# Attention's PSUM banks laid out anew: single-bank exponentials in a ring of three, maxima reduced two banks at a time in a ring of four

## The chip, the cores and the metric

The kernel runs on one core of a Trainium2 chip. The metric is the device time of one execution in microseconds (us). The kernel before took 2843.19 us, the median of three runs (2843.05 to 2844.39). Five engines work side by side, each on an instruction list of its own: TensorE (PE in the profile, its weight loads PEld), VectorE (DVE), ScalarE (ACT), GpSimd (POOL) and SyncE (SP), which issues DMAs. They wait for each other through semaphores. TensorE writes its results to PSUM, which here is one tensor `bank` of eight banks, each 128 partitions by 512 float32.

## The reference, cut to what matters

A small language-model tower over 2048 tokens of width 192: token embedding, two selective-scan blocks, a third with 64 states, then a feed-forward block with attention in which each of four experts takes half of the tokens. What the change touches is the attention of 12 heads of width 16 over 2048 positions:

```python
qkv = x_qkv.reshape(B, N, 3, NUM_HEADS, HEAD_DIM).transpose(2, 0, 3, 1, 4)
q, k, v = (qkv[0], qkv[1], qkv[2])
scale = HEAD_DIM ** (-0.5)
attn = jax.nn.softmax(jnp.einsum('bhqd,bhkd->bhqk', q, k) * scale, axis=-1)
x_attn = jnp.einsum('bhqk,bhkd->bhqd', attn, v)
x_mlp = jax.nn.gelu(x_mlp, approximate=False)
```

## The kernel before, in words

Everything up to about 2061 us of the span (embedding, the three scan blocks, routing, projections) is outside the change. Attention then works in 12 steps: three groups of four heads (`NG`, `HG`), and within a group four chunks of 512 queries (`NC`). A step has 16 turns, one per tile of 128 keys (`KT`).

Queries and keys are stored in `q_stack` and `k_stack` as stacks of 96 rows of bfloat16 parts, with three more rows for the negated maximum of each query. Two things are computed from them.

- Scores for the exponential (`attn_pe`, L1346 to L1369): per turn and head one matmul of 128 keys by 512 queries, into banks 0 to 3. They come in two halves of two heads. ScalarE (`attn_act`, L726 to L733) takes the exponential of a half, two banks, in one instruction of 128x1024. A half's matmuls wait (`f_p`) until the exponential of the same half in the turn before is done.
- Maxima of the step ahead (`max_pe`, L1319 to L1330): 64 matmuls of 128 queries by 512 keys per step, four in each turn, in a ring of three banks, 5 to 7. VectorE (`max_dve`, L983 to L998) reduces each bank to one column of `max_part` in one instruction of 128x512. A matmul waits (`f_mred`) for the reduction three before it. At the step's end VectorE reduces the parts (L988), TensorE transposes them (`max_end`, L1332), VectorE makes three bfloat16 rows of them, and SP copies these by DMA into the query stack (`put_maxima`, L439). The next step's first score waits for them (`f_qrow`).

The value products (`values`, L1336) multiply the exponentials in `p_slot` with the values, four heads side by side in 32 columns each, and add up over the step's turns in bank 4. VectorE copies the result out (`take_o`, L1000). One column of ones in the values gives the sum of each softmax.

The order on TensorE in a turn is written out by hand: the scores of the first half, one maximum, the scores of the second half, one maximum, the value products of the turn before, two maxima. In the first turn of a step the first four maxima stand ahead, and there are no value products; in the last there are no maxima but the step's transpose. The 64 maxima of the first step (the opening) are computed before the first score, with the value rows (`value_rows`, L1308), in a ring of five banks from 0, between blocks of eight; the first eight value rows come ahead of them. The last step has no maxima ahead.

Behind attention come the MLP products (`fc1`, L1392) in banks 0 to 3, the softmax sums (`pick_sums`, bank 4) and their spreading (`spread_sums`, banks 5 to 7). GpSimd loads the next group's queries when a step's exponentials are done (L547 to L549).

Of the kernel before, what the change touches and what calls it, by code (L numbers as in the profile page):

```python
# [60 lines left out]
PAIRS = ((0, 0), (0, 1), (1, 0), (1, 1), (0, 2), (2, 0))  # L61
KR = len(PAIRS) * HD
SEARCH_BITS, SEARCH_ROUNDS = 5, 6
V_RING = 5
MAX_RING = 3


def build(nc, x, emb, norm_w, w_in, conv_w, conv_b, x_proj, dt_w, dt_b, a_log, d_skip, w_out, ffn, consts, out):


    with ExitStack() as ctx:
# [384 lines left out]
        def _(pool):  # L456
# [88 lines left out]
            load_k(pool, 1)  # L545
            for g in range(NG - 1):
                for c in range(NC):  # L547
                    pool.wait_ge(f_p, 2 * KT * (NC * g + c + 1) + P0)
                    load_q(pool, g + 1, c)  # L549
                if g + 2 < NG:  # L550
                    load_k(pool, g + 2)
# [3 lines left out]
        def _(act):  # L555
# [169 lines left out]

            def attn_act(step):  # L726
                for kt in range(KT):
                    for half in range(2):
                        act.wait_ge(f_st, (step * (2 * KT)) + (2 * kt + half + 1))

                        act.wait_ge(f_pv, step * KT + (kt - 1 + PV0))
                        act.activation(p_slot[:, 2 * (kt % 2) + half], bank[:, 2 * half:2 * half + 2, :],  # L732
                                       ACT.Exp).then_inc(f_p, 1)  # L733
            for g in range(NG):
                with act.Fori(0, NC) as c:
# [14 lines left out]
        def _(dve):  # L750
# [230 lines left out]
                                             ALU.mult, ALU.subtract).then_inc(f_qk_left, 1)  # L981

            def max_dve(step):  # L983
                for m in range(HG * 4 * 4):
                    dve.wait_ge(f_mscore, step * (HG * 4 * 4) + (m + 1))
                    dve.tensor_reduce(max_part[:, m // 4, m % 4:m % 4 + 1], bank[:, 5 + m % MAX_RING, :], AX_X, ALU.max).then_inc(f_mred, 1)  # L986
                dve.wait_ge(f_mred, (step + 1) * (HG * 4 * 4))
                dve.tensor_reduce(max_q[:], max_part[:], AX_X, ALU.max).then_inc(f_mx, 1)  # L988
                dve.wait_ge(f_mxt, step + 1)
                dve.wait_ge(f_qrow, step * 48)  # L990
                turned = bank[0:HG * 4, 7, 0:P]
                dve.tensor_scalar(max_row[:, 0, :], turned, -1.0, None, ALU.mult).then_inc(f_max_part, 1)
                dve.wait_ge(f_max_part, step * 3 + 2)
                dve.scalar_tensor_tensor(max_left, turned, -1.0, max_row[:, 0, :], ALU.mult, ALU.subtract).then_inc(f_max_part, 1)
                dve.wait_ge(f_max_part, step * 3 + 3)
                dve.tensor_copy(max_row[:, 1, :], max_left).then_inc(f_max_part, 1)
                dve.wait_ge(f_max_part, step * 3 + 4)
                dve.tensor_tensor(max_row[:, 2, :], max_left, max_row[:, 1, :], ALU.subtract).then_inc(f_mxrow, 1)  # L998

            def take_o(step, g, c):  # L1000
                dve.wait_ge(f_pv, (step + 1) * KT + PV0)
                dve.tensor_scalar(xa[:, g, bass.ds(c * CK, CK)], bank[:, 4, :], 1.0, None, ALU.mult).then_inc(f_attn, 1)
            max_dve(0)
            for t in range(4):
                dve.wait_ge(f_qk_store[t], 16 * len(PAIRS))
# [36 lines left out]
        def _(pe):  # L1042
# [276 lines left out]
            def max_pe(step, g, c, ms):  # L1319

                for m in ms:
                    head, qt, r = m // 16, m // 4 % 4, m % 4
                    if m < MAX_RING:
                        pe.wait_ge(f_mred, step * 64)
                        if m == 2:
                            pe.wait_ge(f_mxrow, step)
                    else:
                        pe.wait_ge(f_mred, step * 64 + (m + 1 - MAX_RING))
                    pe.matmul(bank[:, 5 + m % MAX_RING, :], q_stack[0:KR, q_cols(c, head, P, qt * P)],  # L1329
                              k_stack[g % 2][0:KR, head, r * CK:(r + 1) * CK], start=True, stop=True).then_inc(f_mscore, 1)  # L1330

            def max_end(step):  # L1332
# [2 lines left out]

            def values(step, g, kt):  # L1336

                pe.wait_ge(f_p, step * (2 * KT) + (2 * (kt + 1) + P0))
                if kt == 0:
                    pe.wait_ge(f_attn, step + O0)  # L1340
                for h in range(HG):
                    ins = pe.matmul(bank[32 * h:32 * h + 32, 4, :], v_sb[:, kt, HG * g + h, :], p_slot[:, 2 * (kt % 2) + h // 2, h % 2, :],  # L1342
                                    start=kt == 0, stop=kt == KT - 1, tile_position=(0, 32 * h), skip_group_check=True)
                ins.then_inc(f_pv, 1)

            def attn_pe(step, g, c, ahead):  # L1346

                for kt in range(KT):

                    ms = list(range(4 * kt + 4, 4 * kt + 8)) if kt < KT - 1 else []  # L1350
                    if kt == 0:
                        if ahead:
                            max_pe(step + 1, *ahead, range(4))
                        pe.wait_ge(f_qrow, (step + 1) * 48)
                    for half in range(2):
                        pe.wait_ge(f_p, step * (2 * KT) + (2 * kt + half - 1 + P0))
                        for h in range(2 * half, 2 * half + 2):
                            ins = pe.matmul(bank[:, h, :], k_stack[g % 2][0:KR + 3, h, kt * P:(kt + 1) * P],  # L1358
                                            q_stack[0:KR + 3, q_cols(c, h, CK)], start=True, stop=True)
                        ins.then_inc(f_st, 1)  # L1360
                        if ahead:
                            max_pe(step + 1, *ahead, ms[half:half + 1])
                    if ahead and kt == KT - 1:
                        max_end(step + 1)
                    if kt:
# [26 lines left out]
            def fc1(items):  # L1392

                for item in items:
                    f, c = item // NC, item % NC
                    if item >= 4:
                        pe.wait_ge(f_mlp, item - 3)
                    for i in range(2):
                        ins = pe.matmul(bn(item % 4), w1t[0:CH + i, i, f * P:(f + 1) * P], yw[0:CH + i, i, ck(c)],  # L1399
                                        start=i == 0, stop=i == 1)  # L1400
# [110 lines left out]
```

## Time and profile before

| | |
|---|---|
| median of three runs | 2843.19 us |
| the profiled execution's own time | 2850.3 us |
| its span | 2848.5 us |
| mean granted clock of TensorE | 0.931 |
| busy: TensorE, VectorE, ScalarE, GpSimd | 2453.9, 2236.8, 2040.8, 1538.4 us |
| exponentials (L732) | 384 of 128x1024, mean 1021 ns |
| reductions of the maxima (L986) | 768 of 128x512, mean 683 ns |

The span is the time from the first to the last instruction of the profiled execution; the execution's own time holds what lies around it. Busy times overlap, since the engines work side by side. The granted clock is the share of TensorE's full speed of 2.4 GHz; it stands at 1.00 or at 0.50 (1.2 GHz), and a value between is a mean over a stretch.

### The profile page before, as it was taken

What the parts mean: (1) busy time and instruction counts of PE and PEld (TensorE: products, weight loads), DVE (VectorE), ACT (ScalarE), POOL (GpSimd) and SP (SyncE); (2) the same over time, 40 slices, a digit from 0 to 9 for tenths busy, and PEclk for the clock granted to TensorE, in tenths of its full rate; (3) what the DMA queues carried; (4) which work ended last, traced back from release to release, by engine and by line L of the source; (5) the groups of instructions that cost most, each with busy time, mean ns of one, the idle gap of its engine ahead of it and who ended that gap; (6) DMA issues with size and microseconds to landing.
All of it is one profiled execution on the core that took longest, in us unless ns stands there. A gap on an engine that the chain in (4) does not pass through costs nothing.

```text
span 2848.5 us, 42774 instructions
## 1 busy us (share of the span) xinstructions
PE 2453.9 (86%) x11674; PEld 1064.9 (37%) x11674; DVE 2236.8 (79%) x2608; ACT 2040.8 (72%) x3299; POOL 1538.4 (54%) x845
## 2 busy tenths in 40 slices
PE   5888988888899788888888888885599989999998
PEld 2244433444433444444444444433232222222233
DVE  4689966799955899999999999957288778888422
ACT  1799955899826999999999999932226556666720
POOL 2289951599902899999999999934300000000000
PEclk9799998899998999999999999995769999999999
DMA  3212100322002111211211111120320010000000
GB/s 54 58 51 68 46 19 0 94 58 59 31 0 55 50 37 37 59 35 37 59 35 35 37 37 36 35 52 0 113 87 6 12 29 12 6 7 0 1 0 22
DMA packets 64881, 104.53 MB, mean 37 GB/s; under 512 B 15852, under 2 KB 23023, under 8 KB 64688
## 3 DMA queue, kind: packets, MB, share of 16 engines
q1 hardware_dynamic: 62320, 95.47, 12.1%
q0 software_dynamic: 2464, 7.87, 1.3%
q8 instruction: 48, 0.79, 0.1%
q14 instruction: 49, 0.40, 0.0%
HBM read 77.20 MB, written 16.52 MB: 33 GB/s over the span
## 4 chain that ended last, share of the span: by engine, by line
PE 48%; ACT 22%; DVE 13%; issue 12%; DMA 3%; SPq 1%; ACTq 1%; DVEq 1%; POOL 0%; POOLq 0%
ACT region L647 12%; PE bank L1212 8%; ACT weights L671 7%; DVE region L902 7%; PE bank L1329 7%; PE bank L1196 6%; PE bank L1358 5%; PE bank L1342 5%; PE bank L1108 3%; PE bank L1229 2%; PE bank L1448 2%; PE bank L1399 1%; PE bank L1141 1%; DVE region L827 1%; DMA spare<-c_row 1%
## 5 line engine op out<-in xcount | busy, mean ns | idle before, releaser
L498 POOL TENSOR_TENSOR region<-region,c_row 128x1024 f32<-128x1024 f32 x576 | 1249.2, 2205 | 52.1 <-DVE region L902 50.7
L902 DVE TENSOR_TENSOR_SCAN region<-weights,state,bank 128x512 f32<-128x512 f32 x864 | 1028.6, 1260 | 23.2 <-PE bank L1212 21.1
L647 ACT ACTIVATE region<-scratch,spare 128x384 f32<-128x384 f32 x1344 | 794.6, 607 | 11.6 <-PE bank L1212 10.5
L1212 PE MATMUL bank<-ident,region 128*128 128x128 f32 x4608 | 641.6, 283 | 157.3 <-ACT region L647 146.9
L1212 PEld LDWEIGHTS bank<-ident,region 128*128 128x128 f32 x4608 | 502.6, 143 | 641.3 <-DVE region L902 474.9
L1196 PE MATMUL bank<-region,fold 128*64 128x512 f32 x2304 | 632.7, 629 | 30.9 <-DVE region L868 26.5
L986 DVE TENSOR_REDUCE max_part<-bank 128x1 f32<-128x512 f32 x768 | 478.3, 683 | 129.4 <-PE bank L1329 128.9
L732 ACT ACTIVATE scratch<-bank 128x1024 f32<-128x1024 f32 x384 | 372.9, 1021 | 230.3 <-PE bank L1358 230.1
L671 ACT ACTIVATE weights<-scratch,a 128x512 f32<-128x512 f32 x576 | 410.5, 713 | 11.4 <-DVE region L902 11.0
L671 ACT ACTIVATE weights<-spare,a 128x512 f32<-128x512 f32 x576 | 412.4, 716 | 3.4 <-DVE region L902 3.3
L902 DVE TENSOR_TENSOR_SCAN region<-weights,bank 128x512 f32<-128x512 f32 x288 | 328.3, 1202 | 30.0 <-PE bank L1212 22.0
L329 POOL DMA_DIRECT2D spare<-qk_parts x8 | 5.5, 681 | 417.8 <-ACT scratch L732 417.8
L1329 PE MATMUL bank<-region,spare 96*128 96x512 bf16 x512 | 192.6, 424 | 38.3 <-DMA spare<-qk_parts 33.6
L1342 PE MATMUL bank<-scratch,region 128*32 128x512 f32 x1536 | 205.1, 611 | 0.4 <-ACT scratch L732 0.4
L1358 PE MATMUL bank<-spare,region 99*128 (+1 forms) x512 | 158.1, 396 | 13.5 <-DMA spare<-c_row 11.7
L1196 PEld LDWEIGHTS bank<-region,fold 128*64 128x64 f32 x2304 | 115.7, 136 | 142.6 <-issue 91.6
L478 POOL TENSOR_TENSOR region<-scratch,spare 128x384 f32<-128x384 f32 x192 | 162.4, 847 | 4.3 <-ACT scratch L640 4.0
L466 POOL TENSOR_TENSOR region<-region,scratch 128x1536 f32<-128x1536 f32 x6 | 20.5, 3440 | 260.8 <-ACT scratch L589 260.8
L1108 PE MATMUL bank<-region,weights 96*128 96x512 f32 x288 | 140.8, 650 | 0.0
L1329 PEld LDWEIGHTS bank<-region,spare 96*128 (+1 forms) x512 | 43.3, 101 | 190.0 <-DVE max_part L986 115.4
L1329 PE MATMUL bank<-scratch,spare 96*128 96x512 bf16 x256 | 90.6, 401 | 5.9 <-DMA spare<-qk_parts 3.5
L1108 PEld LDWEIGHTS bank<-region,weights 96*128 96x128 f32 x288 | 59.7, 210 | 84.2 <-issue 82.4
(200 smaller groups left out, 1787.5 us busy)
## 6 DMA issues: line engine op xcount, KB each, us to landing
c_row<-c_rows SPq DMA_DIRECT2D x384, 128.0 KB, 2.8
spare<-region SPq DMA_DIRECT2D x12, 384.0 KB, 6.3
scratch<-region SPq DMA_DIRECT2D x12, 384.0 KB, 6.8
delta_rows<-region SPq DMA_DIRECT2D x6, 768.0 KB, 4.1
spare<-delta_rows SPq DMA_DIRECT2D x6, 768.0 KB, 8.1
scratch<-delta_rows SPq DMA_DIRECT2D x6, 768.0 KB, 8.3
qk_parts<-scratch SPq DMA_DIRECT2D x12, 384.0 KB
qk_parts<-region SPq DMA_DIRECT2D x12, 384.0 KB
```

The source lines that it names most:

```text
L498: pool.tensor_tensor(group[:, :, 0:CK], group[:, :, 1:CK + 1], c_row[:, i, :].unsqueeze(1).broadcast_to([P, 2, CK]), ALU.mult).then_inc(s_ ...
L647: act.activation(bu_t[:, i, b, :, m, :], dtu_t[:, 4 * c + b], ACT.Copy, scale=b_t[:, bass.ds(s * 2 + ((4 * c + b) * n + 2 * i + m), 1)]).t ...
L671: act.activation(a_slot[:, (UNITS * i + u_) % A_SLOTS, :], d_rep[c % 2][:, u_, :], ACT.Exp, scale=a_sb[k][:, u_, bass.ds(s + i, 1)]).then_ ...
L732: act.activation(p_slot[:, 2 * (kt % 2) + half], bank[:, 2 * half:2 * half + 2, :], ACT.Exp).then_inc(f_p, 1)
L902: dve.tensor_tensor_scan(h_slot[:, NJ * i + j, half, 1:CK + 1], a_slot[:, (UNITS * i + u_) % A_SLOTS, :], bn(BU_BANK + (UNITS * i + u_) % ...
L986: dve.tensor_reduce(max_part[:, m // 4, m % 4:m % 4 + 1], bank[:, 5 + m % MAX_RING, :], AX_X, ALU.max).then_inc(f_mred, 1)
L1108: ins = pe.matmul(bn(b), w_in_sb[:, i, m * P:(m + 1) * P], xn[:, i, ck(c)], start=i == 0, stop=i == 1)
L1196: ins = pe.matmul(bank[D64 * half:D64 * half + D64, j, :], fold[:], h_slot[:, NJ * i + j, half, 0:CK], start=first, stop=last, tile_positi ...
L1212: ins = pe.transpose(bank[:, BU_BANK + (UNITS * i + u_) % BU_BANKS, b * P:(b + 1) * P], bu_t[:, i, b, u_].rearrange("p n d -> p (n d)"), i ...
L1329: pe.matmul(bank[:, 5 + m % MAX_RING, :], q_stack[0:KR, q_cols(c, head, P, qt * P)], k_stack[g % 2][0:KR, head, r * CK:(r + 1) * CK], star ...
L1342: ins = pe.matmul(bank[32 * h:32 * h + 32, 4, :], v_sb[:, kt, HG * g + h, :], p_slot[:, 2 * (kt % 2) + h // 2, h % 2, :], start=kt == 0, s ...
L1358: ins = pe.matmul(bank[:, h, :], k_stack[g % 2][0:KR + 3, h, kt * P:(kt + 1) * P], q_stack[0:KR + 3, q_cols(c, h, CK)], start=True, stop=True)
```

## The change

The eight banks are given out anew, for attention alone. Scores for the exponential go through a ring of three single banks, 0 to 2: each head has an exponential of its own, of one bank (128x512), and each score matmul waits for the exponential three scores before it. The value products move from bank 4 to bank 3. The maxima go through four banks, 4 to 7, in two pairs: VectorE reduces a pair in one instruction of 2x512 columns to two columns of `max_part`, and only the first matmul of a pair waits, for the reduction two pairs before. `f_p` and `f_st` now count four to a turn and `f_mred` 32 to a step, so GpSimd's wait before a load of queries counts by four as well. The value rows' ring shrinks from five banks to three. The fourth of the MLP products, which goes to bank 3, waits for the last output to be copied out. The order of the matmuls on TensorE is unchanged.

```diff
-V_RING = 5
-MAX_RING = 3
+V_RING = 3
+ST_RING = 3
+MAX_BANKS = (4, 5, 6, 7)
...
-                    pool.wait_ge(f_p, 2 * KT * (NC * g + c + 1) + P0)
+                    pool.wait_ge(f_p, HG * KT * (NC * g + c + 1) + P0)
...
-                    for half in range(2):
-                        act.wait_ge(f_st, (step * (2 * KT)) + (2 * kt + half + 1))
+                    for h in range(HG):
+                        act.wait_ge(f_st, (step * (HG * KT)) + (HG * kt + h + 1))
 
                         act.wait_ge(f_pv, step * KT + (kt - 1 + PV0))
-                        act.activation(p_slot[:, 2 * (kt % 2) + half], bank[:, 2 * half:2 * half + 2, :],
+                        act.activation(p_slot[:, 2 * (kt % 2) + h // 2, h % 2, :], bank[:, (HG * kt + h) % ST_RING, :],
                                        ACT.Exp).then_inc(f_p, 1)
...
-                for m in range(HG * 4 * 4):
-                    dve.wait_ge(f_mscore, step * (HG * 4 * 4) + (m + 1))
-                    dve.tensor_reduce(max_part[:, m // 4, m % 4:m % 4 + 1], bank[:, 5 + m % MAX_RING, :], AX_X, ALU.max).then_inc(f_mred, 1)
+                for m in range(HG * 4 * 2):
+                    dve.wait_ge(f_mscore, step * (HG * 4 * 4) + (2 * m + 2))
+                    pair = bank[:, 6:8, :] if m % 2 else bank[:, 4:6, :]
+                    dve.tensor_reduce(max_part[:, m // 2, 2 * (m % 2):2 * (m % 2) + 2], pair, AX_X, ALU.max).then_inc(f_mred, 1)
...
-                    if m < MAX_RING:
-                        pe.wait_ge(f_mred, step * 64)
+                    if m == 0 or m == 2:
+                        pe.wait_ge(f_mred, step * 32)
                         if m == 2:
                             pe.wait_ge(f_mxrow, step)
-                    else:
-                        pe.wait_ge(f_mred, step * 64 + (m + 1 - MAX_RING))
-                    pe.matmul(bank[:, 5 + m % MAX_RING, :], q_stack[0:KR, q_cols(c, head, P, qt * P)],
+                    elif m % 2 == 0:
+                        pe.wait_ge(f_mred, step * 32 + (m // 2 - 1))
+                    pe.matmul(bank[:, MAX_BANKS[m % 4], :], q_stack[0:KR, q_cols(c, head, P, qt * P)],
...
-                    for half in range(2):
-                        pe.wait_ge(f_p, step * (2 * KT) + (2 * kt + half - 1 + P0))
-                        for h in range(2 * half, 2 * half + 2):
-                            ins = pe.matmul(bank[:, h, :], k_stack[g % 2][0:KR + 3, h, kt * P:(kt + 1) * P],
-                                            q_stack[0:KR + 3, q_cols(c, h, CK)], start=True, stop=True)
-                        ins.then_inc(f_st, 1)
-                        if ahead:
-                            max_pe(step + 1, *ahead, ms[half:half + 1])
+                    for h in range(HG):
+                        m = HG * kt + h
+                        pe.wait_ge(f_p, step * (HG * KT) + (max(m + 1 - ST_RING, 0) + P0))
+                        pe.matmul(bank[:, m % ST_RING, :], k_stack[g % 2][0:KR + 3, h, kt * P:(kt + 1) * P],
+                                  q_stack[0:KR + 3, q_cols(c, h, CK)], start=True, stop=True).then_inc(f_st, 1)
+                        if ahead and h % 2:
+                            max_pe(step + 1, *ahead, ms[h // 2:h // 2 + 1])
...
                     if item >= 4:
                         pe.wait_ge(f_mlp, item - 3)
+                    elif item == 3:
+                        pe.wait_ge(f_attn, NG * NC + O0)
```

## Rows read from the trace of the kernel before

**Rows 1.** Stretch of one step: busy us and count by engine, clock, DMA, GB/s.
```profile
2210.00:2260.00 50.00, 47.52 (x257) 13.96 (x257) 41.22 (x70) 31.12 (x32) 0.68 (x1) 0.97 0.02 5
```

**Rows 2.** Chain of waits in mid-step: start us, us, what; five pieces between.
```profile
2242.76 0.99 PE bank L1342 x8
...
2245.60 0.99 PE bank L1342 x8
```

**Rows 3.** Timeline of a turn: start, us, engine, line, operation, count, idle and releaser.
```profile
2249.79 2.48 DVE L986 TENSOR_REDUCE max_part<-bank 128x1 f32<-128x512 f32 x4 [0.35 <-PE bank L1329]
...
2252.20 0.60 PE L1329 MATMUL bank<-region,spare 96*128 96x512 bf16 x2
...
2252.63 2.48 DVE L986 TENSOR_REDUCE max_part<-bank 128x1 f32<-128x512 f32 x4 [0.36 <-PE bank L1329]
2252.64 0.60 PE L1358 MATMUL bank<-spare,region 99*128 x2
...
2253.30 0.60 PE L1358 MATMUL bank<-spare,region 99*128 x2
2253.36 1.94 ACT L732 ACTIVATE scratch<-bank 128x1024 f32<-128x1024 f32 x2 [0.90 <-PE bank L1358]
...
2253.73 0.38 PE L1329 MATMUL bank<-region,spare 96*128 96x512 bf16 x1
...
2254.04 1.06 PE L1342 MATMUL bank<-scratch,region 128*32 128x512 f32 x8
```

**Rows 4.** Groups of instructions by shape, whole span: busy us, mean ns; idle before.
```profile
L732 ACT ACTIVATE scratch<-bank 128x1024 f32<-128x1024 f32 x384 | 372.9, 1021 | 230.3 <-PE bank L1358 230.1
L620 ACT ACTIVATE region<-bank,vec_sb 128x512 f32<-128x512 f32 x36 | 24.5, 682 | 17.6 <-PE bank L1157 12.8 <-PE bank L1159 4.7
...
L741 ACT ACTIVATE region<-bank 128x512 f32<-128x512 f32 x24 | 14.3, 597 | 41.5 <-PE bank L1399 41.5
...
L789 DVE SCALAR_TENSOR_TENSOR region<-bank,resid 96x1024 f32<-96x1024 f32 x8 | 9.8, 1221 | 7.1 <-PE bank L1075 7.1
```

**Rows 5.** Timeline of the last step, the one without maxima.
```profile
2673.91 1.94 ACT L732 ACTIVATE scratch<-bank 128x1024 f32<-128x1024 f32 x2 [4.48 <-PE bank L1358]
...
2674.99 1.95 PE L1358 MATMUL bank<-spare,region 99*128 99x512 bf16 x4 [0.77 <-ACT scratch L732]
...
2694.59 1.06 PE L1342 MATMUL bank<-scratch,region 128*32 128x512 f32 x8
...
2698.83 1.07 PE L1342 MATMUL bank<-scratch,region 128*32 128x512 f32 x8
```

**Rows 6.** Stretches at two steps' starts, TensorE: busy, clock, DMA, GB/s.
```profile
2264.00:2266.00 2.00, 2.00 (x6) 0.50 0.00 0
...
2577.00:2579.00 2.00, 2.00 (x10) 1.00 0.00 0
```

**Rows 7.** Timeline of a step's first turn at the lower clock.
```profile
2262.86 1.04 PE L1358 MATMUL bank<-spare,region 99*128 99x512 bf16 x2 [1.67 <-DMA spare<-c_row]
...
2264.11 1.06 PE L1358 MATMUL bank<-spare,region 99*128 99x512 bf16 x2
```

**Rows 8.** Timeline of a step's last maxima.
```profile
2255.04 0.61 PE L1329 MATMUL bank<-region,spare 96*128 96x512 bf16 x2
...
2255.47 1.29 DVE L986 TENSOR_REDUCE max_part<-bank 128x1 f32<-128x512 f32 x2 [0.35 <-PE bank L1329]
```

**Rows 9.** Timeline of the opening maxima, over one set of value rows.
```profile
2061.67 4.87 DVE L986 TENSOR_REDUCE max_part<-bank 128x1 f32<-128x512 f32 x8 [36.40 <-PE bank L1329]
...
2064.80 0.10 PEld L1329 LDWEIGHTS bank<-region,spare 96*128 96x128 bf16 x1 [0.50 <-DVE max_part L986]
...
2066.49 3.82 PE L1329 MATMUL bank<-region,spare 96*128 96x512 bf16 x7
...
2067.16 3.08 DVE L986 TENSOR_REDUCE max_part<-bank 128x1 f32<-128x512 f32 x5 [0.62 <-PE bank L1329]
```

**Rows 10.** The copy of a step's output: ns min/median/max, first and last start.
```profile
L1002 DVE TENSOR_SCALAR region<-bank x12: 691/692/693, 2158.3 to 2709.9; 128x512 f32 x9, 128x512 f32<-128x512 f32 x3
```

More of the change, by code:

```diff
@@ L983, in max_dve @@
             def max_dve(step):
-                for m in range(HG * 4 * 4):
-                    dve.wait_ge(f_mscore, step * (HG * 4 * 4) + (m + 1))
-                    dve.tensor_reduce(max_part[:, m // 4, m % 4:m % 4 + 1], bank[:, 5 + m % MAX_RING, :], AX_X, ALU.max).then_inc(f_mred, 1)
-                dve.wait_ge(f_mred, (step + 1) * (HG * 4 * 4))
+                for m in range(HG * 4 * 2):
+                    dve.wait_ge(f_mscore, step * (HG * 4 * 4) + (2 * m + 2))
+                    pair = bank[:, 6:8, :] if m % 2 else bank[:, 4:6, :]
+                    dve.tensor_reduce(max_part[:, m // 2, 2 * (m % 2):2 * (m % 2) + 2], pair, AX_X, ALU.max).then_inc(f_mred, 1)
+                dve.wait_ge(f_mred, (step + 1) * (HG * 4 * 2))
                 dve.tensor_reduce(max_q[:], max_part[:], AX_X, ALU.max).then_inc(f_mx, 1)
@@ L1001, in take_o @@
                 dve.wait_ge(f_pv, (step + 1) * KT + PV0)
-                dve.tensor_scalar(xa[:, g, bass.ds(c * CK, CK)], bank[:, 4, :], 1.0, None, ALU.mult).then_inc(f_attn, 1)
+                dve.tensor_scalar(xa[:, g, bass.ds(c * CK, CK)], bank[:, 3, :], 1.0, None, ALU.mult).then_inc(f_attn, 1)
             max_dve(0)
@@ L1336, in values @@
             def values(step, g, kt):
-                pe.wait_ge(f_p, step * (2 * KT) + (2 * (kt + 1) + P0))
+                pe.wait_ge(f_p, step * (HG * KT) + (HG * (kt + 1) + P0))
                 if kt == 0:
@@ L1341, in values @@
                 for h in range(HG):
-                    ins = pe.matmul(bank[32 * h:32 * h + 32, 4, :], v_sb[:, kt, HG * g + h, :], p_slot[:, 2 * (kt % 2) + h // 2, h % 2, :],
+                    ins = pe.matmul(bank[32 * h:32 * h + 32, 3, :], v_sb[:, kt, HG * g + h, :], p_slot[:, 2 * (kt % 2) + h // 2, h % 2, :],
                                     start=kt == 0, stop=kt == KT - 1, tile_position=(0, 32 * h), skip_group_check=True)
```

## The prediction

> **What bounds the kernel now.** The page's busy shares came first: TensorE leads VectorE and ScalarE, but shares mix stages, and the change lives only in the attention stage, about 2061 to 2710 us. So I went on to the stretches. In 2210 to 2260 us TensorE is busy 47.52 of 50 us, VectorE 41.22, ScalarE 31.12 [rows 1]. In the chain of waits the value products of two turns in a row (a turn is one of the sixteen key tiles of a step) begin at 2242.76 and 2245.60, 2.84 us apart, and the five pieces left out between them are all TensorE's matmuls [rows 2]. It goes on so for as long as a step lasts.
>
> The timeline of one turn says the same [rows 3]. VectorE reduces four banks in 2.48 us and idles 0.36 for TensorE; ScalarE does two exponentials in 1.94 and idles 0.90 for TensorE. Is a maximum's matmul ever held by its ring of three? The one at 2252.20 needs the second of the four reductions that begin at 2249.79. Four take 2.48 and two 1.29 [rows 3, 8], so they start 0.60 apart and one lasts 0.69: the second ended at 2251.08, 1.1 us early. TensorE is held by nothing. A cheaper reduction pays nothing there, and any new hold on TensorE is paid in full.
>
> **The new order, step by step.** TensorE's order within a turn stays S0 S1 M S2 S3 M, values, M M (S a score, M a maximum). New are the holds: a score now waits for the exponential three scores back. For S0, S1 and S2 that is one of the turn before, long done. For S3 it is S0's, of the same turn.
>
> How soon can that be done? S0 starts at 2252.64; S2 at 2253.30 and S3 0.60-0.38=0.22 later, 2253.52: S3 stands 0.88 behind S0. (0.38 is one matmul of the two in 0.60, spaced as the rest, 0.43 for two from 2253.30 to 2253.73.) The first exponential starts at 2253.36, 0.50 after the start of the last score it reads (2252.64+0.22) [rows 3]. A 128x512 pass from PSUM takes 597 ns; the 1024-wide exponential 1021 [rows 4], so a half costs more than half. From an exponential's end to the score it holds: 2673.91+1.02=2674.93 to 2674.99, 0.06, and in that row TensorE stands 0.77 us for just such a hold [rows 5]. Together 0.50+0.60+0.06=1.16 against 0.88: **S3 stands 0.28 us in every turn**, with the second M, the values and the next turn queued behind it. The turn becomes 3.12 us.
>
> Nothing takes it back. VectorE has two reductions a turn; the nearest double-width pass from PSUM takes 1221 ns [rows 4], with the overlap of 0.08 seen between single ones about 1.14 each. Counted from S0, the pair before the values is complete at 1.16+0.22+0.43=1.81, reduced by 3.03, and its banks are wanted at 3.12+0.44=3.56. The pair behind the values is complete at 3.34, reduced by 4.56, wanted at 5.8. ScalarE has four exponentials of 0.60, 2.4 in 3.12 us; their second wait, on values two turns back, is met long before. Its idle time is the cover for the narrower passes; without it they would cost 2.4-1.94=0.46 a turn.
>
> How many turns? Eleven of twelve steps also compute maxima for the step ahead. In the last turn of a step the hold lies under the wait for the last maximum, which leaves 11x15=165. In some first turns TensorE runs at the lower clock (granted 0.50, 1.2 GHz), in other steps at 1.00 [rows 6]. At 0.50, S0 starts at 2262.86, S2 at 2264.11 and S3 0.43 later, 1.68 behind S0 [rows 7]; a single matmul lasts 1.06-0.43=0.63, so S0's exponential is done at 0.63+0.12+0.60=1.35: no hold. Over all step starts some 15 turns are of this kind. 150x0.28=**42.0 us**.
>
> Bounds: if ScalarE frees the bank 0.10 before its recorded end (two of 1.02 take 1.94) the hold is 0.18, 27 us; if a pass costs as much as the dearest one of this width from PSUM, 682 ns [rows 4], it is 0.37, 55 us. I take the middle, since 597 is the plain form and S3's release was measured.
>
> End of a step. The last reduction now ends at 2255.47+1.29=2256.76 [rows 8]. The new last pair is complete at 2255.04+0.23+0.43=2255.70, plus 1.22 is 2256.92, 0.16 later, and the transpose, the small rows, the DMA to the query stack and the next step's first score follow it: 11x0.16=1.8 us (0 to 0.3 each). The last exponential ends 2.6 behind S0 (starts 0.50 apart) and not later than the two 1024-wide ones do now, so SP's and POOL's loads, which wait for it or for the maxima, are late by no more than that.
>
> The last step has no maxima. Its turns alternate between two lengths, 2698.83-2694.59=4.24 for two, 2.12 each [rows 5]. New: S3 at 1.16, values 0.31 behind (as 2253.73 to 2254.04), the next S0 0.99 behind those: 2.46. 13x0.34=4.4 us (3 to 6).
>
> The opening maxima run at the lower clock, in blocks of eight with value rows between; a block takes 2067.16-2061.67=5.49 us [rows 9]. In pairs, counted from a block's last maximum (2064.80): its pair is complete at 0.67; behind the value rows the next maximum starts at 1.69 (2066.49), its partner at 2.12, complete at 2.79; the second reduction starts at 3.93; the third needs the first's banks (free at 4.01) and 0.06+0.43+0.67 until its pair is there: 5.17; the fourth likewise 6.31. The block is 6.31-0.67=5.64, so 7x0.15=1.0 us. Bounds: minus 2 (32 at 1.14 against 64 at 0.60) to plus 2.
>
> Value rows in a ring of three: half of them lie in VectorE's and TensorE's long wait for the loads (36.40, rows 9), half come once a block. The new wait before item 3 of the MLP products: the last output's copy starts at 2709.9 and takes 0.69 [rows 10], when TensorE has three items to do first. Nothing for both; uncovered, under 1 us once.
>
> Sum 42.0+1.8+4.4+1.0=49.2 us. The profiled execution took 2850.3 (span 2848.5), so 2899.5 with the change; it lies 7.1 above the median of the timed runs, 2843.2, so I predict **2892 us**.
>
> The change also lets two more scores a turn raise a semaphore. The pair of maxima at 2252.20, whose first raises one, takes 0.60; the pair of scores at 2252.64, whose first raises none, takes 0.60 too [rows 3]: no price, and none is in the sum. The Trainium skill, page "TensorE: Matmul & The Clock Gate", section "The cost: per-tile semaphore tail", has such increments serialise at about 26 ns each; as an estimate that adds 2x0.026x192=10 us, 2902. The trace doesn't bear it out, and it is rival (c).
>
> **The rivals.**
> (a) Faster: VectorE sets the turn. It is busy 2.48 of 2.84 us and its idle 0.36 is just a handover; with TensorE and VectorE in such a closed loop the pairs make 2x1.14+0.36=2.64, 0.20 less, 176 turns, minus 35: 2808. It decides if the bank behind the values is what TensorE stands for, and if S3's hold fits in the slack. Against: that bank is free 1.1 us early. 5%.
> (b) No difference: S0's exponential is done when S3 comes up. That needs a pass in 0.88-0.56=0.32 us; no row is near. 1.8+1.0 remain: 2846. 4%.
> (c) The increments cost. The only longer gap behind one is 0.31 into the values, 0.09 above 0.22; if the three since the last gap share it, 0.03 each, two more a turn cost 0.06, 11 us: 2903. The rule of the Trainium skill named above would do this; the trace's equal spacings speak against it. 6%.
> (d) The gaps bring the lower clock into steady turns. Eight matmuls at 0.43 and values at twice 0.99 make 5.4, 2.3 more than 3.12; in a tenth of the turns 18x2.3=41 us: 2933. Against: the last step has a gap in every second turn and holds its clock. 4%.
> (e) ScalarE sets the turn: 3.12/4=0.78 per exponential needed, 0.60 recorded. 1%.
>
> **How the numbers follow.** Forecast 80%, (a) 5, (b) 4, (c) 6, (d) 4, (e) 1. Its own range is the hold's 27 to 55 with the small terms at 2 to 10: 29 to 65, of which the outer end is unlikely on both sides at once, 2870 to 2908. Reaching to (c) and a little below makes 2868 to 2912. A measurement of this kernel tells nothing under about 0.2%, 6 us, from no change: faster 5% by (a), same 5% by (b) and what lies near it, slower 90%.
>
> **What would show it.** Right: a steady turn of 3.12 us; once a turn TensorE stands before S3 and ScalarE's exponential releases it; exponentials near 600 ns, pair reductions near 1220; VectorE and ScalarE idle some 0.7 to 0.8 a turn, both for TensorE. Wrong: a turn of 2.84 with no stand (b), a shorter turn (a), scores 0.25 apart (c), a granted clock below 1.00 in mid-step (d).

## The result, and the profile after

The changed kernel takes 2910.3 us, the median of four runs (2906.38 to 2914.49), the kernel before 2843.79 (2843.05 to 2850.62) beside it. The ratio is 1.0214, 95% interval 1.0194 to 1.0234: slower by 66.5 us. The prediction was 2892, range 2868 to 2912. Two executions of the kernel before (4597.19 and 3944.96 us) and one of a variant (3847.14) in the experiments below were slow ones, and no median given there holds them. The profiled execution took 2909.93 us (span 2907.8), 59.6 more than the one of before.

First the timeline of the changed kernel over one steady turn (start us, duration us, engine, line; "x4" merges four in a row; in brackets the idle time before and who ended it).

```profile
2251.53 0.60 PE L1331 MATMUL bank<-region,spare 96*128 96x512 bf16 x2
...
2251.97 0.60 PE L1360 MATMUL bank<-spare,region 99*128 x2
2252.17 1.23 DVE L988 TENSOR_REDUCE max_part<-bank 128x2 f32<-128x1024 f32 x1 [0.31 <-PE bank L1331]
...
2252.41 0.38 PE L1331 MATMUL bank<-region,spare 96*128 96x512 bf16 x1
...
2252.47 2.06 ACT L733 ACTIVATE scratch<-bank 128x512 f32<-128x512 f32 x4 [1.06 <-PE bank L1360]
2252.63 0.89 PE L1360 MATMUL bank<-spare,region 99*128 x2
2253.12 0.10 PEld L1360 LDWEIGHTS bank<-spare,region 99*128 99x128 bf16 x1 [0.61 <-ACT scratch L733]
...
2253.35 0.38 PE L1331 MATMUL bank<-region,spare 96*128 96x512 bf16 x1
...
2253.66 1.06 PE L1344 MATMUL bank<-scratch,region 128*32 128x512 f32 x8
...
2254.66 0.61 PE L1331 MATMUL bank<-region,spare 96*128 96x512 bf16 x2
```

Read against [rows 3]. The turn starts at 2251.53 and again at 2254.66: 3.13 us where it was 2.84. The two last scores of a turn, S2 and S3, now take 0.89 instead of 0.60. The weight load of S3 begins at 2253.12, after 0.61 us without a load, and ScalarE's exponential ends the wait: S0 at 2251.97, its exponential at 2252.47, 0.50 later, over at 2253.07, S3 at 2253.12. That is 1.15 behind S0. VectorE still idles for TensorE, now twice a turn, and ScalarE 1.06 us once.

The chain of waits shows how the turn is made up now (start, duration, what).

```profile
2242.76 0.23 PE bank L1360
...
2243.09 0.60 ACT scratch L733
2243.70 0.05 issue
2243.74 0.39 PE bank L1360
2244.13 0.22 PE bank L1331
2244.35 0.99 PE bank L1344 x8
2245.34 0.54 PE bank L1331 x2
```

In [rows 2] the chain ran through TensorE alone. Now each turn has S0, an exponential, the hand-over and S3 in it, 3.12 us from 2242.76 to the like piece at 2245.88. S1, the maximum and S2 lie beside the exponential.

The groups that answer to [rows 4] (mean ns of one behind the comma, idle time of the engine before them):

```profile
L733 ACT ACTIVATE scratch<-bank 128x512 f32<-128x512 f32 x768 | 397.7, 603 | 262.0 <-PE bank L1360 260.8
...
L988 DVE TENSOR_REDUCE max_part<-bank 128x2 f32<-128x1024 f32 x384 | 466.6, 1224 | 194.1 <-PE bank L1331 193.9
```

Exponentials keep ScalarE busy 397.7 us, 25 more than before; it idles 262.0 for TensorE instead of 230.3. VectorE idles 194.1 for TensorE ahead of its 384 reductions, where it idled 129.4 ahead of the 768 of before. Both engines wait longer for the busiest one.

Where the 59.3 us between the spans lie, by where things begin in the two traces ("maximum" is the reduction to `max_q` at a step's end):

| stretch | before | after | difference |
|---|---|---|---|
| up to the first maximum of the opening | 2061.04 | 2062.81 | 1.8 |
| opening, first maximum to the step's maximum (L988 of before, L990) | 43.98 | 45.13 | 1.2 |
| 11 steps, from the maximum to the next step's first score | 72.1 | 70.6 | -1.5 |
| 11 steps, first score to first value products | 52.8 | 59.2 | 6.4 |
| 11 steps, first value products to the next maximum | 438.2 | 484.5 | 46.3 |
| last step, to the copy of its output | 41.8 | 47.0 | 5.2 |
| all behind it | 138.6 | 138.6 | 0.0 |

### The profile page after: what moved, and what is told of

It is laid out like the page before. It is cut to its first block, busy times and chain, and to the rows that moved or that the text cites. A ratio compares the mean times of both kernels' runs of the same rounds, so it can differ in the third digit from the quotient of the medians.

```text
span 2907.8 us, 43245 instructions
## 1 busy us (share of the span) xinstructions
PE 2488.4 (86%) x11674; PEld 1056.0 (36%) x11674; DVE 2226.7 (77%) x2224; ACT 2066.2 (71%) x3683; POOL 1538.5 (53%) x845
## 4 chain that ended last, share of the span: by engine, by line
PE 44%; ACT 25%; DVE 13%; issue 12%; DMA 2%; ACTq 1%; SPq 1%; DVEq 1%; POOL 1%; POOLq 0%
ACT region L648 12%; PE bank L1214 7%; ACT weights L672 7%; DVE region L903 7%; PE bank L1198 6%; PE bank L1344 5%; PE bank L1331 5%; PE bank L1360 4%; ACT scratch L733 3%; PE bank L1231 2%; PE bank L1110 2%; PE bank L1451 2%; PE bank L1402 1%; PE bank L1143 1%; DVE max_part L988 1%
## 5 line engine op out<-in xcount | busy, mean ns | idle before, releaser
L499 POOL TENSOR_TENSOR region<-region,c_row 128x1024 f32<-128x1024 f32 x576 | 1248.1, 2200 | 52.5 <-DVE region L903 51.2
L988 DVE TENSOR_REDUCE max_part<-bank 128x2 f32<-128x1024 f32 x384 | 466.6, 1224 | 194.1 <-PE bank L1331 193.9
L733 ACT ACTIVATE scratch<-bank 128x512 f32<-128x512 f32 x768 | 397.7, 603 | 262.0 <-PE bank L1360 260.8
L1360 PE MATMUL bank<-spare,region 99*128 (+1 forms) x512 | 179.9, 405 | 34.2 <-DMA spare<-c_row 16.2
L1360 PE MATMUL bank<-spare,scratch 99*128 (+1 forms) x256 | 91.0, 404 | 19.3 <-DMA spare<-c_row 11.9
L1360 PEld LDWEIGHTS bank<-spare,region 99*128 99x128 bf16 x512 | 50.0, 100 | 156.4 <-ACT scratch L733 90.6
```

The source lines that it names most:

```text
L499: pool.tensor_tensor(group[:, :, 0:CK], group[:, :, 1:CK + 1], c_row[:, i, :].unsqueeze(1).broadcast_to([P, 2, CK]), ALU.mult).then_inc(s_ ...
L733: act.activation(p_slot[:, 2 * (kt % 2) + h // 2, h % 2, :], bank[:, (HG * kt + h) % ST_RING, :], ACT.Exp).then_inc(f_p, 1)
L988: dve.tensor_reduce(max_part[:, m // 2, 2 * (m % 2):2 * (m % 2) + 2], pair, AX_X, ALU.max).then_inc(f_mred, 1)
L1360: pe.matmul(bank[:, m % ST_RING, :], k_stack[g % 2][0:KR + 3, h, kt * P:(kt + 1) * P], q_stack[0:KR + 3, q_cols(c, h, CK)], start=True, st ...
```

## The experiments

The runs below were made in three batches, each with runs of the kernel before beside it: 2852.44 us beside the first four, 2850.33 beside the next four, 2852.02 beside the last three. A difference from the kernel before is taken within its batch. The changed kernel ran in the first batch alone, so a difference from it in the other two rests on the kernel before having taken about the same in all three.

**The change again.** 

> The changed kernel once more, unchanged, as the anchor of this series. The hold theory (S3 waits 0.28 us for S0's exponential in each turn at full clock, 13 turns of 11 steps at the least) gives about 49 us over the kernel before; the first measurement gave 66 by medians and 59 by the two profiles. If the rest is a longer stay of TensorE's lower clock after the gap at each step's start, the difference lies again between 55 and 68 us and the steps differ among themselves, while a steady turn stays at 3.13. If it is a second fixed cost, every step costs the same.

Measured 2904.87 us (2903.11 to 2909.75) against 2852.44 before; ratio 1.0175 (1.0151 to 1.0199), 52.4 us, a little under the 55 to 68 expected. In its trace a steady turn is 3.13 us (value products at 2300.46 and 2303.59), and in ten of eleven steps the stretch between first value products and next maximum is 43.5 to 44.5 us, in the eleventh 45.1.

```profile
2300.46 1.06 PE L1344 MATMUL bank<-scratch,region 128*32 128x512 f32 x8
...
2303.59 1.07 PE L1344 MATMUL bank<-scratch,region 128*32 128x512 f32 x8
```

So the hold is a fixed cost, and what differs from step to step is mostly the start (4.2 to 6.3 us). Between the two measurements of the change the ratio itself differs, 1.0214 and 1.0175, with intervals that only just meet.

**Single-bank exponentials alone**, in a ring of four banks, with the maxima of before:

```diff
 # against the kernel before
-                        act.activation(p_slot[:, 2 * (kt % 2) + half], bank[:, 2 * half:2 * half + 2, :],
+                        act.activation(p_slot[:, 2 * (kt % 2) + h // 2, h % 2, :], bank[:, h, :],
...
+                    for h in range(HG):
+                        m = HG * kt + h
+                        pe.wait_ge(f_p, step * (HG * KT) + (max(m + 1 - HG, 0) + P0))
+                        pe.matmul(bank[:, h, :], k_stack[g % 2][0:KR + 3, h, kt * P:(kt + 1) * P],
+                                  q_stack[0:KR + 3, q_cols(c, h, CK)], start=True, stop=True).then_inc(f_st, 1)
```

> Single-bank exponentials alone: the kernel before, its maxima as they were, but each head's score has its own exponential and waits for the one four scores back (banks 0 to 3). Hold theory: the wait falls on a turn before, nothing is held, a turn takes 2.84 us, the kernel 2844 (2840 to 2848). Rival, the narrower passes cost by themselves (0.46 us of ScalarE per turn on the path) or the two more semaphore increments do: 2.90 to 3.1 us per turn, 2855 to 2900.

Measured 2850.4 us, ratio 0.9990 (0.9975 to 1.0005): no difference from the 2852.44 beside it. The 2840 to 2848 expected started from the faster runs of the first result. Its timeline:

```profile
2250.71 0.61 PE L1329 MATMUL bank<-region,spare 96*128 96x512 bf16 x2
...
2251.65 2.06 ACT L732 ACTIVATE scratch<-bank 128x512 f32<-128x512 f32 x4 [0.77 <-PE bank L1358]
...
2253.55 0.60 PE L1329 MATMUL bank<-region,spare 96*128 96x512 bf16 x2
```

The turn is 2.84 us, ScalarE takes 2.06 for four narrow passes and is idle for 0.77: their cover holds. Neither the narrower passes nor two more semaphore increments a turn cost anything. What is left of the change is the fourth score bank, taken away, and the maxima in pairs, which the next run tests.

**Single reductions in the new layout:**

```diff
 # against the changed kernel
-                for m in range(HG * 4 * 2):
-                    dve.wait_ge(f_mscore, step * (HG * 4 * 4) + (2 * m + 2))
...
+                for m in range(HG * 4 * 4):
+                    dve.wait_ge(f_mscore, step * (HG * 4 * 4) + (m + 1))
+                    dve.tensor_reduce(max_part[:, m // 4, m % 4:m % 4 + 1], bank[:, MAX_BANKS[m % 4], :], AX_X, ALU.max).then_inc(f_mred, 1)
...
+                    else:
+                        pe.wait_ge(f_mred, step * 64 + (m - 3))
```

> The changed kernel with VectorE reducing one bank at a time again, in the same four banks: each maximum waits for the reduction four before it. Hold theory: the reductions are off the path, the turn stays 3.13 us, the kernel stays within 4 us of the changed one, 2 less from the ends of the steps. Rival, the pair reduction itself holds TensorE (a pair has to be complete before it starts): 10 to 20 us faster than the changed kernel.

Measured 2899.12 us (2896.05 to 2909.56), ratio 1.0165 (1.0132 to 1.0197), against 1.0175 with pairs: the intervals overlap almost wholly. The 5.8 us between the medians are more than the 4 expected. In the steps the traces show hardly a difference: the last two scores begin at 2250.08 and 2253.20, a turn of 3.12, and the undisturbed stretch from first value products to the next maximum is 43.39 us against 43.55, the 0.16 a step at its end that the pair costs. The opening is another matter. From the first maximum's matmul to the step's maximum it takes 39.55 us here, against 45.04 and 45.14 in the two traces of the changed kernel and 43.98 before, since VectorE now goes through all 64 reductions without a break:

```profile
2060.66 38.90 DVE L987 TENSOR_REDUCE max_part<-bank 128x1 f32<-128x512 f32 x64 [36.44 <-PE bank L1330]
```

So the pairs cost nothing in a steady turn, but 5.5 us once, in the opening, against single reductions in the same four banks. That is about what lies between the medians.

**A dose of the hold**, `ST_RING = 2`:

> The changed kernel with the scores in a ring of two banks: a dose of the hold. S2 waits for S0's exponential (1.16 after S0 instead of 0.66), S3 for S1's (1.66 instead of 0.22 after S2), so a turn takes 2.84+0.78=3.62 us. 11x(13x0.78+0.15)=113, some 6 for turns at the lower clock, 12 in the last step, 1 in the opening: 132 over before, 2976 (2965 to 2990). Rival, the cost of the change is not the hold: less than 20 us over the changed kernel.

Measured 3005.9 us (3004.73 to 3006.93), ratio 1.0532 (1.0508 to 1.0556): 153.5 us over before, 132 were expected. A steady turn of its timeline:

```profile
2333.01 0.60 PE L1331 MATMUL bank<-scratch,spare 96*128 96x512 bf16 x2
...
2333.95 2.17 ACT L733 ACTIVATE scratch<-bank 128x512 f32<-128x512 f32 x4 [1.45 <-PE bank L1360]
...
2334.60 0.88 PE L1360 MATMUL bank<-spare,region 99*128 99x512 bf16 x2 [0.34 <-ACT scratch L733]
...
2336.63 0.60 PE L1331 MATMUL bank<-scratch,spare 96*128 96x512 bf16 x2
```

3.62 us, to the hundredth what the two holds give: S2 stands until 2334.60, S3 0.5 later (0.88 for two instead of 0.60). The hold's arithmetic is right for a second dose. The 22 us that are missing are not in the steady turn. First scores to first value products take 70.3 us over eleven steps instead of 52.8, where 6 more were expected and 17.5 came. The stretches behind them have 122.6 more instead of 113, and in six of the eleven they last 51.1 to 51.4 where 50.3 is the shortest. The last step takes 17.0 more instead of 12. The stretch from first score to first value products is 6.3 to 6.5 us long in all eleven steps; in the one from 2298.8 to 2305.0 us the granted clock is 0.50 throughout.

**The hold nearly taken away, by order alone.** The two maxima among the scores of a turn now stand together between S2 and S3 (S0 S1 S2 M M S3 in place of S0 S1 M S2 S3 M):

```diff
 # against the changed kernel
                     for h in range(HG):
                         m = HG * kt + h
+                        if ahead and h == 3:
+                            max_pe(step + 1, *ahead, ms[0:2])
...
-                        if ahead and h % 2:
-                            max_pe(step + 1, *ahead, ms[h // 2:h // 2 + 1])
```

> The changed kernel with one score moved: a turn issues S0 S1 S2 M M S3, values, M M, so that S3 comes up 1.10 us behind S0 instead of 0.88. Hold theory: of the hold of 0.28 some 0.06 stays, a steady turn takes 2.90 us instead of 3.13, and the kernel takes 16 to 20 us more than the kernel before (9 from the turns, 2 from the ends of the steps, 1 from the opening, 5 from the last step, which has no maxima to put ahead): 30 less than the changed kernel. Rival, the ring of three banks or the pair reductions cost in another way than by this hold: the turn stays above 3.0.

Measured 2872.1 us, ratio 1.0069 (1.0047 to 1.0090), 21.8 us over before, where 16 to 20 were expected, and 33 under the changed kernel. Its turn is 2.91 us, where 2.90 was worked out:

```profile
2302.04 1.07 PE L1344 MATMUL bank<-scratch,region 128*32 128x512 f32 x8
...
2304.63 0.39 PE L1362 MATMUL bank<-spare,region 99*128 99x512 bf16 x1
2304.95 1.06 PE L1344 MATMUL bank<-scratch,region 128*32 128x512 f32 x8
```

Banks, passes, pairs and semaphores are those of the change; three quarters of the turn's loss are gone with the order of three matmuls.

**S3 behind the values:**

```diff
 # against the changed kernel
+                    for h in range(3):
+                        score(h)
+                    if ahead:
+                        max_pe(step + 1, *ahead, ms[0:2])
                     if ahead and kt == KT - 1:
                         max_end(step + 1)
                     if kt:
                         values(step, g, kt - 1)
+                    score(3)
                     if ahead:
                         max_pe(step + 1, *ahead, ms[2:])
```

> The changed kernel with S3 behind the values: S0 S1 S2 M M, values, S3 M M. S3 is never held; but S2 of the next turn now waits for S3's exponential, 1.16 behind S3 where it would come up 1.10 behind it: a hold of 0.06 again, turn 2.90 us. The end of a step has S3's exponential between the last two sets of values, 1 us on a path that only the loads at the two group borders follow: 2 us. Kernel 17 to 22 us over the kernel before. Rival as for the run above: the turn stays above 3.0.

Measured 2860.32 us, ratio 1.0037 (1.0023 to 1.0052), 10.0 us over before where 17 to 22 were expected. The timeline of two turns:

```profile
2296.79 1.07 PE L1344 MATMUL bank<-scratch,region 128*32 128x512 f32 x8
...
2297.79 0.39 PE L1360 MATMUL bank<-spare,region 99*128 99x512 bf16 x1
...
2298.22 2.30 ACT L733 ACTIVATE scratch<-bank 128x512 f32<-128x512 f32 x4 [0.53 <-PE bank L1360]
...
2298.45 0.81 PE L1360 MATMUL bank<-spare,region 99*128 99x512 bf16 x3
...
2299.63 1.06 PE L1344 MATMUL bank<-scratch,region 128*32 128x512 f32 x8
```

The turn is 2.84 us: no hold at all, not the 0.06 expected. The exponential of S3 begins 0.43 behind it (2298.22 against 2297.79) and not 0.50, so it is over by the time the next S2 comes up, and 11x13x0.06=9 us less are lost. On the other hand the end of a step does lie on the path: from the maximum to the next first score it takes 74.9 us over eleven steps, against 70.6 in the changed kernel, and it is longer also in the steps where no group ends. Two errors of the expectation, the first the larger.

**The gap at a step's start filled** with matmuls that nobody reads:

```diff
 # against the kernel before (seven), and against the changed kernel (nine)
                         if ahead:
                             max_pe(step + 1, *ahead, range(4))
+                        for _ in range(7):
+                            pe.matmul(bank[:, 0, :], k_stack[g % 2][0:KR, 0, 0:P], q_stack[0:KR, q_cols(c, 0, CK)], start=True, stop=True)
                         pe.wait_ge(f_qrow, (step + 1) * 48)
```

> The kernel before with seven matmuls that nobody reads (into bank 0, free then) ahead of the wait for the rows of maxima, to fill TensorE's idle 2 to 3 us at each step's start. Clock theory: in the profile of before the stretch from a step's first score to its first value products takes 3.47 us at full clock and 4.5 to 6.1 in the eight steps of eleven in which the granted clock is at 0.50 for a while; with the gap filled it is 3.47 in nine of eleven (the two group borders wait 11 us for loads). 10 to 14 us faster than before. Rival, the low clock is not decided by this gap, or the seven matmuls delay the scores (0.43 each at the low clock): 0 to 6 us slower.

> The same with nine such matmuls in the changed kernel, whose gap is 2.3 us after its four maxima. Clock theory for what the change costs beyond the holds: the starts of ten of its eleven steps show the low clock and take 4.9 to 6.3 us instead of 4.2, and some steps lose 1 to 1.5 more behind it; filled, 10 to 16 us less than the changed kernel, and the difference to the kernel before with the same filling is the holds alone, 47 to 52 us. Rival, no effect of the filling: the same time as the changed kernel.

Measured: before with seven 2845.79 us, ratio 0.9977 (0.9962 to 0.9992), 4.5 us under before; changed with nine 2896.89, ratio 1.0159 (1.0137 to 1.0180), 8.0 under the changed kernel of the first batch. Both gain less than expected, and the stretches say why. In the kernel before, first score to first value products falls from 52.8 to 41.8 us in sum (3.5 in eight of eleven steps), the stretch behind loses 2.3, but the first scores come 5.0 later. In the changed kernel the three sums go from 59.2 to 48.4, from 484.5 to 479.2 and from 70.6 to 72.3.

With both filled the difference is 51.1 us, as expected of the holds alone. Without the filling it was 52.4. The medians show no share of the clock in what the change costs, within their scatter of some us; the two differences come from different batches.

**Fewer of them, in three kernels** (the first expectation says nine of eleven steps with seven; the trace has eight):

> The kernel with single-bank exponentials in a ring of four and the maxima of before, and five unread matmuls (not seven) ahead of the wait for the rows of maxima. Seven of them brought the stretch from first score to first value products down to 3.47 us in nine of eleven steps (14 us in all by the profiles), but the first scores came 5 us later in sum. If five still hold the clock, 11x2x0.22 = 5 us of that come back and the finer exponentials give 0.16 at a step's start: 9 to 13 us less than before. Rival, five are too few and the clock falls in most steps: within 4 us of before.

> The kernel before with five unread matmuls at the same place: 8 to 11 us less than before by the same reasoning, 1 to 2 more than the run above. Rival as above: within 4 us of before.

> The changed kernel with S3 behind the values and five unread matmuls: the hold is gone and the low clock mostly too, what is left are the ends of the steps and the last step, 5 to 8 us. Without the filling it took 10 us more than before, so with it 0 to 4 us more. Rival, the filling does nothing here, since this order leaves TensorE 6.7 us between maximum and first score: 10 us more than before.

| kernel | us | ratio to before | 95% interval |
|---|---|---|---|
| single-bank exponentials in a ring of four, maxima of before, five | 2834.14 | 0.9935 | 0.9921 to 0.9948 |
| before, five | 2842.62 | 0.9966 | 0.9952 to 0.9980 |
| changed, S3 behind the values, five | 2851.03 | 0.9993 | 0.9984 to 1.0003 |

The first beats both kernels, the one before by 17.9 us and the changed one, of the first batch, by 71. It was expected 9 to 13 under before. The second falls in the range given. Their difference, 8.5 us, is larger than the 1 to 2 expected of the finer exponentials. By the two profiles 4.1 us lie between first score and first value products (39.1 against 43.2), 1.7 behind, 2.2 in the last step (40.0 against 42.2) and 1.0 ahead of the first scores. Without the filling the same pair differed by 52.8 against 48.6 in the first of these stretches and by 41.8 against 39.9 in the last step, so the finer exponentials give some 2 us there, which no expectation had. Part of the rest is chance: in the trace of the second, two of the eleven steps still lost their clock (6.08 and 4.82 us). The third is level with before.

The timeline and the clock at the start of a step of the first (second fence: busy us and count of TensorE, its loads, VectorE, ScalarE, GpSimd; granted clock; DMA), beside [rows 6, 7]:

```profile
2262.29 1.24 PE L1355 MATMUL bank<-spare,region 96*128 96x512 bf16 x5
2263.95 0.60 PE L1360 MATMUL bank<-spare,region 99*128 99x512 bf16 x2 [0.42 <-DMA spare<-c_row]
...
2267.18 1.07 PE L1342 MATMUL bank<-scratch,region 128*32 128x512 f32 x8
```

```profile
2264.00:2266.00 2.00, 2.00 (x9) 0.76 (x10) 1.19 (x2) 1.54 (x4) 0.00 (x0) 1.00 0.00 0
```

TensorE is idle 0.42 us before the first score instead of 1.67, the two scores take 0.60 instead of 1.04, the granted clock is 1.00 where it was 0.50, and the value products come 3.23 us behind the first score instead of 6.03.

## Why the prediction was right or wrong, point by point

**What bounds the kernel.** Right: TensorE in a steady turn. Single reductions and pairs gave the same turn in the new layout (3.12 and 3.13), wide and narrow exponentials the same in a ring of four (2.84).

**The hold of S3.** Right in kind and size: 1.15 behind S0 against the 1.16 worked out, the turn 3.13 against 3.12. Its terms can be read one by one in the trace after: 0.50, 0.60 and 0.05. Experiments of both signs confirm it: more of it (3.62, as worked out), less (2.91), none (2.84).

The Trainium skill, page "Perfetto Trace Analysis", section "Optimization Strategy", reads a gap that repeats on the busiest engine as a possible sign that there is too little buffer room for the next tile. Here the trace agrees: the gap before S3 is there in each turn with three banks and gone with four.

**How often, 150 turns, 42.0 us.** The stretch in which thirteen turns of each step lie grew by 3.93 us where the clock is at 1.00 (39.62 to 43.55); 13x0.29+0.16 is 3.93. That is 43.1 us for eleven steps, with the ends of the steps in it. The other 3.2 us of the stretch's 46.3 lie in single steps: four of the eleven take 0.9 to 1.5 us longer than 43.55, at the lower clock that lasts past the first value products, where before one took 1.7 longer than 39.62.

**The starts of the steps: the term that was mis-sized.** The prediction took the turns at the lower clock for turns without a cost, and their number for given. Without a cost is right: where a start (first score to first value products) ran wholly at the lower clock it took 6.03 to 6.11 before and 6.08 or 6.09 after. But there were more of them. Three of eleven starts ran wholly at full clock before and one after, in both traces of the change. Such a start holds two turns and grows from 3.47 to 4.22. Three of them make 2.3 us, with the clocks as before, and the sum had 2.0 (7 of its 150 turns); the starts cost 6.4. With the gap filled in both kernels they still differ by 6.6 (41.8 to 48.4), since most of them then run at full clock and pay the 0.75.

What makes the lower clock more frequent was not shown by an experiment. The hold is not needed for it: the runs with nearly no hold and with none have one and two starts wholly at full clock, while the ring of four, with the maxima of before, has five. What the runs with few such starts share is the ring of four for the maxima. Before, the fourth of the maxima ahead of the first score waits for a reduction; with four banks none waits, TensorE is done sooner, and its idle stretch grows, in the second step from 1.76 to 2.56 us (TensorE's lines alone, before and after):

```profile
2158.03 0.82 PE L1329 MATMUL bank<-region,spare 96*128 96x512 bf16 x3
2159.64 0.39 PE L1329 MATMUL bank<-region,spare 96*128 96x512 bf16 x1 [0.79 <-DVE max_part L986]
2161.78 0.60 PE L1358 MATMUL bank<-spare,region 99*128 x2 [1.76 <-DMA spare<-c_row]
```

```profile
2165.73 1.04 PE L1331 MATMUL bank<-region,spare 96*128 96x512 bf16 x4
2169.33 0.60 PE L1360 MATMUL bank<-spare,region 99*128 x2 [2.56 <-DMA spare<-c_row]
```

In the third group's second and third steps it grows from 0.93 and 0.91, with the clock at 1.00 in both, to 1.95 and 1.92, with the clock lower in one. So the new ring of the maxima is the likelier cause; the ring of two, whose starts all ran at the lower clock for a part, does not tell the two apart.

**The end of a step**, 0.16: 0.16 by the comparison of pairs and single reductions. From maximum to first score the step became shorter by 1.5 us in all, which the sum had at nothing.

**The last step**, 4.4: it was 5.2. Its turn is 2.47 or 2.48 against 2.46 worked out:

```profile
2744.60 1.06 PE L1344 MATMUL bank<-scratch,region 128*32 128x512 f32 x8
2745.60 0.82 PE L1360 MATMUL bank<-spare,region 99*128 99x512 bf16 x3
2746.76 0.39 PE L1360 MATMUL bank<-spare,region 99*128 99x512 bf16 x1 [0.34 <-ACT scratch L733]
2747.08 1.07 PE L1344 MATMUL bank<-scratch,region 128*32 128x512 f32 x8
```

Here TensorE itself is idle 0.34 before S3, since no maximum lies between. The count of 13 was right, and those turns grew by 4.4 us. The turn between the first two value products, which the sum left out, grew from 2.69 to 3.76 (over 5 us from its start the granted clock is 0.63, where it was 0.85), and 0.3 came back at the end.

**The opening**, 1.0: 1.2. A block takes 5.62 us (5.64 worked out), since reductions of a pair wait 0.91 us behind the value rows where single ones waited 0.62:

```profile
2069.48 4.71 DVE L988 TENSOR_REDUCE max_part<-bank 128x2 f32<-128x1024 f32 x4 [0.91 <-PE bank L1331]
2075.10 4.71 DVE L988 TENSOR_REDUCE max_part<-bank 128x2 f32<-128x1024 f32 x4 [0.91 <-PE bank L1331]
```

That the sum came out near hides what the run with single reductions shows: it was not the change of banks but the pairs that held the opening up, by 5.5 us against single ones in the same four banks.

**Value rows, MLP wait.** Nothing, as said: the last output's copy starts at 2769.16 and the MLP products at 2769.02 with fourteen matmuls in a row, and all behind the copy takes as long as before.

**The sum.** 49.2 us against 59.6 between the profiles. 1.8 us lie ahead of the first maximum, which in the other traces begins anywhere from 2057.1 to 2067.0, so they can be chance. The eleven steps have 51.2 where the sum had 42.0+1.8: holds and ends at the clocks of before make 43.1+2.3, what lies with the lower clock 3.2+4.1, the gap before the first scores minus 1.5. The last step has 0.8 more, the opening 0.2. Against the medians it was 66.5 in the first measurement and 52.4 in the second, which the sum misses by 3. Why the two differ by 14 us with one pair of kernels stays open: in the second the kernel before is 8.6 us slower and the changed one 5.4 faster.

The measured 2910.3 is above the 2870 to 2908 that the prediction worked out for its own mechanism. It lies inside the stated range only by the margin put on for rival (c), which did not come. The mechanism was right; that the number still fell inside was partly luck.

**The rivals.** (a) VectorE as the bound and (b) no hold fell at the first look at the turn. (c), the price of the increments, is refuted by the ring of four, which raises two more a turn and keeps 2.84: the rule of the Trainium skill named in the prediction, from the section on the per-tile semaphore tail, which states it for tiles that run side by side, doesn't show in these full-width matmuls spaced 0.22 us apart. (d) didn't come in mid-step, where the clock was 1.00, but a milder form of it at the starts did, and the prediction had no term for that. (e) ScalarE: 0.77 us idle a turn in the ring of four.

## What to carry to other kernels

A ring's depth is judged at the place where its user stands in the producer's order. Count from the start of the producer's instruction to the consumer's start (0.50 here), add the consumer's pass (0.60) and the hand-over back (0.06), and compare with the time until the producer comes round to the same bank. Where it falls short, another order of a few instructions can do nearly what another bank would (2.91 and 2.84 us a turn here). An engine that idles for the busiest one gains nothing from a cheaper pass; ask first what banks or waits the cheaper pass costs the busy engine.

## What the runs showed of the hardware that was not expected

- In the kernel before TensorE idles 1.6 to 2.1 us ahead of the first score in seven of eleven steps. In eight of eleven starts the granted clock was then 0.50 (1.2 GHz) for a part or the whole, and the start took 4.5 to 6.1 us in place of 3.47. In the kernel with single-bank exponentials in a ring of four, five matmuls of 0.22 us in the gap kept eight of eleven starts at full clock, where five were without them, and it runs at 0.9935 of before.
- The exponential began 0.50 us behind the score it reads in a steady turn, and 0.43 where S3 stood alone behind the value products. In the last step of the changed kernel a score that comes first behind the value products has 0.51, so that place alone does not give the 0.43; what does stays open.
- Two banks reduced in one pass take 1224 ns, against 683 for one, and the exponential 1021 for two banks against 603 for one. Four narrow exponentials back to back take 2.06 us, two wide ones 1.94: the split costs 0.12 us a turn, where the single passes alone would say 4x0.603-2x1.021=0.37, since they overlap.
